# Probabilities out of the copies' way, exps of a quarter ahead of x1, and fewer, reordered first loads in a two-layer convolution attention kernel

## The chip, the cores and the metric

The kernel runs on the 8 cores of one Trainium2 chip, each on its own two of the 16 images, with no traffic between cores. The metric is the time in microseconds of the slowest core. The kernel before takes 656.63 us as the median of 3 runs (656.23 to 656.69).

## The reference

```python
def _L0_conv_ref(x, ...):                       # 64 channels, 64x64 pixels, 8 heads
    q = relu(_bn(_conv(x, wq, 0), ...))         # 1x1
    k = relu(_bn(_conv(x, wk, 1), ...))         # 3x3
    v = _bn(_conv(x, wv, 0), ...)               # 1x1
    kp = (_unfold(k, 3, 1) + pos).reshape(B, heads, cph, 9, H, W)
    attn = softmax((qh * kp).sum(axis=2), axis=2)          # over the 9 taps
    out = (attn[:, :, None] * _unfold(v, 3, 1)).sum(axis=3)
    return relu(_bn(out, ...))

def _L1_conv_ref(x, Wg, bg, Wt, bt, Wp, bp, Ww, bw):
    g_x, theta_x, phi_x = (projections of x to 32 channels)
    f = einsum('bnd,bdm->bnm', theta_x, phi_x)             # 4096 x 4096 per image
    y = einsum('bnm,bmd->bnd', softmax(f, axis=-1), g_x)
    return Ww @ y + bw + x
```

The output is layer 1 applied to layer 0's output.

## The kernel before, in words

A core holds its two images side by side: 64 channels of image 0 on partitions 0 to 63, of image 1 on 64 to 127. Five instruction streams are written by hand, one for each engine, with semaphores between them; what stands in a stream runs in that order.

**Loads.** SyncE (SP) issues the image in 8 chunks of 8 rows (`load`, two DMAs of 297 KB each, one for each half of the partitions; four chunks fit the ring `xw`). ScalarE (ACT) issues nine DMAs of constants ahead of its own work: `weights`, `bn_pos` (batch norm and positions), `headsum_sel`, and the six of `CONSTS1` for layer 1 (L385 to L389).

**Layer 0** works by quarters of the image, `u` = 0 to 3 (16 rows each). TensorE makes q, k and v (L487, L501) into PSUM; ACT evacuates them with batch norm (`finish_q` L403, `evacuate` L396) into the padded tiles `kp` and `vp`, which VectorE (DVE) and GpSimd (POOL) have cleared as wholes (L284, L465). DVE multiplies q by the shifted k (`prod`, L327, nine taps), TensorE sums over the channels of a head (L519). Then comes the softmax over taps, in two halves: DVE maxima (L339) and differences `lsub` (L343), ACT `Exp` into `attn` (L432), DVE sums (L347), reciprocal, product (L354), ACT the fp16 high part (L441), DVE the low part (L358). TensorE spreads a head's weight over its channels with `sel` (L536, L537), DVE multiplies by the shifted v (`av`, L375), POOL adds the nine taps into `acc` (L477), and ACT makes the finished chunk `x1` of 512 pixels (`finish_x1`, L414). There are two chunks to a quarter; in the ACT stream of quarters 1 to 3 the `finish_x1` of the previous quarter's second chunk stands ahead of the two exps. `products` of the next quarter are interleaved with `av`. In the last quarter layer 1's projections start: ACT writes a rounded part `high` (L74, over `kp`), DVE the rest `low` (L82, over `xw`).

**Layer 1** needs theta and phi in several row blocks of the operands `th` and `ph`. SP copies them between partitions: `copy_near` for image 0, six DMAs of 64 KB for each chunk (L104), then six of 512 KB for image 1, the far copies (L688). Both read `high` and `low`. The 16 blocks `g` of 512 query pixels each take 32 tiles `t`: TensorE makes a score tile (L841), ACT its exp into the ring `prob` of 24 slots (L902), TensorE the weighted sums and the sum of weights (L786, L789). POOL adds six probability tiles into one pair (L716, L719: two additions for each `d` = 0 to 4) so that TensorE has fewer ones-products. In the same stream TensorE computes the next block's maxima (L752), which DVE reduces (L915). `project_out` (L798) and `transpose_back` (L807) finish a block.

**Memory.** Both layers allocate from the same start, so layer 1's first tile lies where layer 0's first two, `xw` and `kp`, lay. In the kernel before that tile is `prob`. `FIRST_SLOT` makes the first six exps write slots 18 to 23, beyond `kp`; the seventh writes slot 0, so ACT first waits for the last near copy and for all far copies, which read that memory:

```python
if g == 0 and t == PRING - FIRST_SLOT:
    act.wait_ge(near_in[(CHUNKS - 1) % COPY_SEMS], near_count(CHUNKS - 1))
    act.wait_ge(far_in, 6 * 16)
```

## Time and profile before

| | |
|---|---|
| median of 3 runs | 656.63 us |
| the profiled execution | 656.71 us |
| its span, first to last instruction, slowest core (core 4) | 654.9 us |
| spans of the 8 cores | 651.1 to 654.9 us |
| TensorE busy | 604.1 us (92%) |
| VectorE busy | 491.3 us (75%) |
| GpSimd busy | 448.6 us (69%) |
| ScalarE busy | 323.9 us (49%) |

The time of the profiled execution is its span and 1.8 us around it. All times below are microseconds from the start of the span of the core named, core 4 where none is. Busy TensorE is not TensorE at its peak, since matmuls are pipelined and their ends are modelled. The last column of the windows view but two, PEclk, is the granted TensorE clock as a share of 2.4 GHz.

### The profile page before, as it was taken

Reading aid. Unit: us, or ns where it says so; the run is one execution under the profiler, and the core shown is the slowest. Engines: PE = TensorE matmul, PEld = TensorE weight load, DVE = VectorE, ACT = ScalarE, POOL = GpSimd, SP = SyncE. Lnnn points to the kernel's source line nnn. Section 1 sums busy time; section 2 is a strip of 40 time slices with the busy share of each in tenths; the row PEclk is TensorE's granted clock in tenths of the full one; section 3 lists DMA queues with packets and bytes.
Section 4 is the critical chain, followed back from the end, with each engine's and each line's share of the span. In section 5 each row is a group of like instructions: output and inputs, shape, how many; then the busy total and the mean of one; then the engine's idle time right before and its main releaser. Section 6 shows DMA issues by size and latency. Waiting matters only on the chain.

```text
span 654.9 us, 10845 instructions; the slowest of 8 cores (651.1 to 654.9 us)
## 1 busy us (share of the span) xinstructions
PE 604.1 (92%) x4146; PEld 337.1 (51%) x4146; DVE 491.3 (75%) x780; ACT 323.9 (49%) x608; POOL 448.6 (69%) x225
## 2 busy tenths in 40 slices
PE   3899979685898999999999999999999999999996
PEld 1334445353665555555555555565555555555432
DVE  3379898797897677777778777777777777787454
ACT  2131311303124566565665666666665665656763
POOL 5006647293923879889797898978989797897900
PEclk9899989797896999999999999999999999999999
DMA  8031100001455000000000000000000000000000
GB/s 196 17 75 39 39 2 2 1 3 36 99 125 129 1 1 8 10 2 9 1 9 1 10 9 2 8 1 9 10 1 9 1 9 9 1 9 1 10 8 9
DMA packets 7427, 14.99 MB, mean 23 GB/s; under 512 B 2032, under 2 KB 2320, under 8 KB 7184
## 3 DMA queue, kind: packets, MB, share of 16 engines
q1 hardware_dynamic: 6176, 13.26, 8.9%
q10 hardware_dynamic: 1200, 1.05, 0.7%
q8 instruction: 33, 0.54, 0.3%
q14 instruction: 18, 0.15, 0.1%
HBM read 5.91 MB, written 2.10 MB: 12 GB/s over the span
## 4 chain that ended last, share of the span: by engine, by line
PE 69%; DVE 2%; SPq 2%; DMA 1%; ACT 1%; issue 1%; ACTq 0%; DVEq 0%
PE ps L786 25%; PE ps L841 21%; PE ps L752 17%; PE ps L798 2%; DMA ph<-xw 1%; SPq L688 1%; PE ps L807 1%; PE ps L761 1%; DVE av L375 1%; SPq L104 1%; PE ps L59 1%; ACT prob L902 1%; DVE tmax L915 0%; PE ps L789 0%; DVE lsum L347 0%
## 5 line engine op out<-in xcount | busy, mean ns | idle before, releaser
L915 DVE TENSOR_REDUCE tmax<-ps 128x1 f32<-128x512 f32 x512 | 316.7, 683 | 97.4 <-PE ps L752 97.3
L902 ACT ACTIVATE prob<-ps 128x512 f32<-128x512 f32 x512 | 262.4, 615 | 133.2 <-PE ps L841 130.8
L716 POOL TENSOR_TENSOR sums<-prob 128x1024 f32<-128x1024 f32 x75 | 177.8, 2371 | 58.8 <-DVE sum_last L929 38.2
L841 PE MATMUL ps<-th,ph 100*128 100x512 f32 x512 | 214.8, 424 | 3.4 <-ACT prob L902 3.1
L752 PE MATMUL ps<-ph,th 96*128 96x512 f32 x512 | 210.1, 411 | 3.4 <-DVE av L375 1.4
L719 POOL TENSOR_TENSOR sums<-sums,prob 128x1024 f32<-128x1024 f32 x75 | 179.2, 2389 | 23.4 <-ACT prob L902 14.9
L786 PE MATMUL ps<-prob,gt 128*32 128x512 f32 x1024 | 168.8, 603 | 0.0
L841 PEld LDWEIGHTS ps<-th,ph 100*128 100x128 f32 x512 | 97.4, 191 | 97.0 <-issue 64.4
L789 PE MATMUL ps<-sums,ones 128*32 128x512 f32 x256 | 121.7, 598 | 0.0
L752 PEld LDWEIGHTS ps<-ph,th 96*128 96x128 f32 x512 | 99.3, 194 | 23.2 <-issue 3.4
L477 POOL TENSOR_TENSOR acc<-acc,av 128x512 f32<-128x512 f32 x56 | 71.3, 1273 | 11.6 <-DVE av L375 4.3
L786 PEld LDWEIGHTS ps<-prob,gt 128*32 128x32 f32 x1024 | 34.9, 109 | 81.2 <-issue 48.3
L477 POOL TENSOR_TENSOR acc<-av 128x512 f32<-128x512 f32 x8 | 10.2, 1273 | 79.0 <-DVE av L375 48.8
L536 PE MATMUL ps<-attn_hi,sel 128*128 128x128 f16 x288 | 40.7, 232 | 20.2 <-DVE attn_lo L358 18.5
L501 PE MATMUL ps<-xw,weights 128*64 128x512 f32 x224 | 57.4, 629 | 0.2
L375 DVE TENSOR_TENSOR av<-ps,vp 128x512 f32<-128x512 f32 x72 | 46.4, 687 | 8.8 <-PE ps L537 7.8
L536 PEld LDWEIGHTS ps<-attn_hi,sel 128*128 128x128 f16 x288 | 29.0, 104 | 42.6 <-DVE attn_lo L358 22.0
L327 DVE SCALAR_TENSOR_TENSOR prod<-kp,pos,ps 128x1024 f32<-128x1024 f32 x36 | 45.5, 1275 | 4.2 <-PE ps L519 2.4
L537 PE MATMUL ps<-attn_lo,sel 128*128 128x128 f16 x288 | 40.3, 231 | 0.0
L789 PE MATMUL ps<-prob,ones 128*32 128x512 f32 x64 | 32.1, 626 | 0.0
L519 PE MATMUL ps<-prod,headsum_sel 128*32 128x128 f32 x576 | 24.1, 290 | 7.2 <-DVE prod L327 7.2
L537 PEld LDWEIGHTS ps<-attn_lo,sel 128*128 128x128 f16 x288 | 30.1, 105 | 0.7 <-issue 0.7
(71 smaller groups left out, 363.8 us busy)
## 6 DMA issues: line engine op xcount, KB each, us to landing
xw<-in_x SPq DMA_DIRECT2D x16, 297.0 KB, 5.1
out_dram<-osb SPq DMA_DIRECT2D x16, 128.0 KB, 2.3
th<-kp SPq DMA_DIRECT2D x16, 64.0 KB, 2.0
ph<-kp SPq DMA_DIRECT2D x16, 64.0 KB, 2.0
th<-kp SPq DMA_DIRECT2D x2, 512.0 KB, 5.5
ph<-kp SPq DMA_DIRECT2D x2, 512.0 KB, 9.0
headsum_sel<-in_headsum_sel ACTq DMA_DIRECT2D x1, 544.0 KB, 10.7
th<-xw SPq DMA_DIRECT2D x8, 64.0 KB, 2.0
```

Source lines behind the costliest of these rows:

```text
L477: nc.gpsimd.tensor_tensor(acc[:, n % 2, :], first_term, av[:, slot, :], ALU.add).then_inc(av_free, 2 if t == 1 else 1)
L501: mm = nc.tensor.matmul(ps[C * i:C * i + C, CONV, :].rearrange("p (a b) -> p a b", b=W), wk[:, s, :] if kind == "k" else wv, xw[:, c % X_R ...
L536: nc.tensor.matmul(out, sel[:, grp, :], attn_hi[:, t, :], start=True, stop=False)
L537: mm = nc.tensor.matmul(out, sel[:, grp, :], attn_lo[:, t, :], start=False, stop=True)
L716: nc.gpsimd.tensor_tensor(sums[:, d], a, b, ALU.add).then_inc(four_added, 1)
L719: nc.gpsimd.tensor_tensor(sums[:, d], sums[:, d], c, ALU.add).then_inc(six_added, 1)
L752: nc.tensor.matmul(ps[:, ring_bank("slot", n), :], th[j][0:KR, q0:q0 + P], ph[j][0:KR, (k // 4) * CH:(k // 4 + 1) * CH], start=True, stop= ...
L786: nc.tensor.matmul(ps[CI * (t % 3):CI * (t % 3) + CI, SUMS, :], gt[:, t, g // CHUNKS * CI:(g // CHUNKS + 1) * CI], prob[:, prob_slot(g, t) ...
L789: nc.tensor.matmul(ps[KR:P, SUMS, :], ones[:], z, start=(s == 0), stop=(s == STEPS - 1)).then_inc(pv_done, 1)
L841: nc.tensor.matmul(ps[:, n % SCORE_BANKS, :], ph[j][0:KR + ROWS, t * P:(t + 1) * P], th[j][0:KR + ROWS, cols], start=True, stop=True).then ...
L902: nc.scalar.activation(prob[:, prob_slot(g, t), :], ps[:, (MT * g + t) % SCORE_BANKS, :], ACT.Exp).then_inc(exp_done, 1)
L915: nc.vector.tensor_reduce(tmax[:, m % 2, k % 4, k // 4:k // 4 + 1], ps[:, ring_bank("slot", n), :], AX_X, ALU.max).then_inc(max_free, 1)
```

## The change

It does three things.

1. **Memory of layer 1.** `ysb`, `osb`, `sum_last`, three of the five pairs of sums (`sums_late`, d = 2 to 4) and an unused tile `rest` now lie where `xw` and `kp` lay; `prob` starts behind the last byte that a copy reads. The ACT wait at the seventh exp is gone and `FIRST_SLOT` with it. The wait for the copies now stands at POOL ahead of the first sum that goes to `sums_late` (block 0, d = 2) and at ACT ahead of the first `copy_sums`, after block 0.
2. **Order on ACT.** In quarters 1 to 3 the two exps stand ahead of `finish_x1`.
3. **First loads.** ACT issues two DMAs, `bn_pos` first and then one of `weights` and `headsum` together (295 KB). The six constants of layer 1 are one tensor (263 KB), issued by SP behind the second chunk of the image; `sel` (524 KB) goes on SP behind the fourth. The clearing of `kp` and `vp` is cut to the border (two small memsets each). The scaling of `sel` on DVE moves from ahead of the first products to behind the differences of quarter 0, and TensorE's wait for it to the first spread.

```diff
+REST = 17920 // 4
...
-        self.const = {name: sb(name, shape) for name, shape in CONSTS1.items()}
+        widths = [n for _, n in CONSTS1.values()]
+        self.consts = sb("consts", [P, sum(widths)])
...
-        weights = sb("weights", [P, 2 * K + 2, C])
+        weights_headsum = sb("weights_headsum", [P, (2 * K + 2) * C + 64])
...
-            for c in range(X_RING):
-                load(c)
+            load(0)
+            load(1)
+            sp.dma_start(both.consts[:], consts["consts"]).then_inc(both.consts1_in, 16)
+            load(2)
+            load(3)
+            sp.dma_start(sel_f[:], consts["sel"]).then_inc(sel_in, 16)
...
-            nc.vector.memset(kp[:], 0.0).then_inc(zeroed, 1)
+            nc.vector.memset(kp[:, 0:HP:HP - 1, :], 0.0).then_inc(zeroed, 1)
+            nc.vector.memset(kp[:, 1:H + 1, 0:WP:WP - 1], 0.0).then_inc(zeroed, 1)
...
-            dve.wait_ge(sel_in, 16)
-            nc.vector.tensor_scalar(sel[:], sel_f, 1.0 / SPLIT, None, ALU.mult).then_inc(sel_ready, 1)
             dve.wait_ge(bn_step, 8 + K)
...
+                if u == 0:
+                    dve.wait_ge(sel_in, 16)
+                    nc.vector.tensor_scalar(sel[:], sel_f[:], 1.0 / SPLIT, None, ALU.mult).then_inc(sel_ready, 1)
                 for h in range(2):
                     dve.wait_ge(exp_ready, 2 * u + h + 1)
...
-            act.dma_start(weights[:], consts["weights"]).then_inc(weights_in, 16)
             act.dma_start(bn_pos[:], consts["bn_pos"]).then_inc(bn_in, 16)
-            act.dma_start(headsum_sel[:], consts["headsum_sel"]).then_inc(sel_in, 16)
-            for name in CONSTS1:
-                act.dma_start(both.const[name][:], consts[name]).then_inc(both.consts1_in, 16)
+            act.dma_start(weights_headsum[:], consts["weights"]).then_inc(weights_in, 16)
...
                 if u == 0:
                     evacuate("v", 1)
-                else:
-                    finish_x1(2 * u - 1)
                 for h in range(2):
                     act.wait_ge(sub_ready, 2 * u + h + 1)
                     nc.scalar.activation(attn[:, :, halves[h]], lsub[:, :, halves[h]],
                                          ACT.Exp).then_inc(exp_ready, 1)
+                if u > 0:
+                    finish_x1(2 * u - 1)
...
-            nc.gpsimd.memset(vp[:], 0.0).then_inc(zeroed, 1)
+            nc.gpsimd.memset(vp[:, 0:HP:HP - 1, :], 0.0).then_inc(zeroed, 1)
+            nc.gpsimd.memset(vp[:, 1:H + 1, 0:WP:WP - 1], 0.0).then_inc(zeroed, 1)
...
+        ysb = sb("ysb", [P, CH])
+        osb = sb("osb", [P, CH])
+        sum_last = sb("sum_last", [P, CH])
+        sums_late = sb("sums_late", [P, SIXES - 2, 2, CH])
+        sb("rest", [P, REST])
         prob = sb("prob", [P, PRING, CH])
...
-        sums = sb("sums", [P, SIXES, 2, CH])
+        sums_early = sb("sums_early", [P, 2, 2, CH])
...
-            return (MT * g + t + FIRST_SLOT) % PRING
+            return (MT * g + t) % PRING
...
+                    if g == 0 and d == 2:
+                        pool.wait_ge(near_in[(CHUNKS - 1) % COPY_SEMS], near_count(CHUNKS - 1))
+                        pool.wait_ge(far_in, 6 * 16)
...
             def copy_sums(f):
+                if f == 0:
+                    act.wait_ge(near_in[(CHUNKS - 1) % COPY_SEMS], near_count(CHUNKS - 1))
+                    act.wait_ge(far_in, 6 * 16)
...
-                    if g == 0 and t == PRING - FIRST_SLOT:
-                        act.wait_ge(near_in[(CHUNKS - 1) % COPY_SEMS], near_count(CHUNKS - 1))
-                        act.wait_ge(far_in, 6 * 16)
```

On ACT, at the end of quarter 0 and the softmax of quarter 1, the stream stood like this before (`xb` is x1, `attn` the exps, `ps` q):

```order
L396 ACTIVATE vp<-ps,shift,inv 128x8x64
L414 ACTIVATE xb<-acc,shift,inv 128x512
L432 ACTIVATE attn<-lsub 128x9x64 x2
L403 ACTIVATE ps<-ps,shift,inv 128x512
L396 ACTIVATE kp<-ps,shift,inv 128x8x64
L403 ACTIVATE ps<-ps,shift,inv 128x512
L441 ACTIVATE attn_hi<-attn 128x9x64 x2
```

and now so:

```order
L404 ACTIVATE vp<-ps,shift,inv 128x8x64
L438 ACTIVATE attn<-lsub 128x9x64 x2
L422 ACTIVATE xb<-acc,shift,inv 128x512
L411 ACTIVATE ps<-ps,shift,inv 128x512
L404 ACTIVATE kp<-ps,shift,inv 128x8x64
L411 ACTIVATE ps<-ps,shift,inv 128x512
L449 ACTIVATE attn_hi<-attn 128x9x64 x2
```

The x1 of the previous quarter went behind both exps; nothing else in the quarter moved.

On DVE, between the constants and the sums of quarter 0's softmax, before:

```order
L304 TENSOR_TENSOR w_out<-ps,w_out 1x64
L307 TENSOR_SCALAR sel<-headsum_sel 128x1024
L327 SCALAR_TENSOR_TENSOR prod<-kp,pos,ps 128x1024 x9
L339 TENSOR_REDUCE lmax<-ps 128x64 x2
L343 TENSOR_TENSOR lsub<-ps,lmax 128x9x64 x2
L347 TENSOR_REDUCE lsum<-attn 128x64 x2
```

and now:

```order
L314 TENSOR_TENSOR consts<-ps,consts 1x64
L335 SCALAR_TENSOR_TENSOR prod<-kp,pos,ps 128x1024 x9
L347 TENSOR_REDUCE lmax<-ps 128x64 x2
L351 TENSOR_TENSOR lsub<-ps,lmax 128x9x64 x2
L355 TENSOR_SCALAR sel<-sel_f 128x1024
L358 TENSOR_REDUCE lsum<-attn 128x64 x2
```

The scaling of `sel` moved over the nine products, the maxima and the differences.

On SP, the first loads are now in this order (before, sixteen image loads stood together, and none of the constants was on SP):

```order
L272 DMA xw<-in_x 64x2x594 x4
L277 DMA consts<-in_consts 128x514
L272 DMA xw<-in_x 64x2x594 x4
L280 DMA sel_f<-in_sel 128x1024
L272 DMA xw<-in_x 64x2x594 x8
```

Four image DMAs are two chunks; the constants now wait behind two chunks, and chunks 2 and 3 behind the constants.

## Rows read from the trace of the kernel before

**Rows 1.** The page: chain that ended last, by engine.
```profile
PE 69%; DVE 2%; SPq 2%; DMA 1%; ACT 1%; issue 1%; ACTq 0%; DVEq 0%
```
**Rows 2.** Windows: stretch, length, busy time of PE, PEld, DVE, ACT, POOL (instructions), PEclk, DMA.
```profile
246.50:614.00 367.50, 367.50 (x2197) 208.95 (x2198) 284.62 (x490) 229.96 (x450) 313.23 (x134) 1.00 0.03 6
```
**Rows 3.** Timeline of the start: start, length, engine, line, operation [idle before <-releaser].
```profile
1.62 0.63 ACTq L387 DMA_DIRECT2D headsum_sel<-in_headsum_sel  x1
...
5.49 0.19 DVE L283 TENSOR_SCALAR veps<-bn_pos 128x4 f32<-128x4 f32 x1 [5.49 <-DMA bn_pos<-in_bn_pos]
...
6.51 3.69 DVE L284 MEMSET kp<- 128x4356 f32 x1 [0.83 <-issue]
...
10.44 1.28 ACT L407 ACT_TABLE_LOAD   x1 [10.44 <-issue]
...
10.92 1.98 PE L487 MATMUL ps<-xw,weights 128*64 128x512 f32 x4 [10.92 <-DMA xw<-in_x]
```
**Rows 4.** Tile `xw`, the second DMA of chunk 0: issue and time to landing.
```profile
L267 SPq DMA_DIRECT2D xw<-in_x x1: 618/618/618, 1.6 to 1.6; - x1
...
DMA to landing us min/median/max: 9.2/9.2/9.2
```
**Rows 5.** Tile `xw`, the two DMAs of chunk 4, with no other loads queued.
```profile
L267 SPq DMA_DIRECT2D xw<-in_x x2: 595/602/608, 38.8 to 39.5; - x2
...
DMA to landing us min/median/max: 3.8/4.2/4.5
```
**Rows 6.** Windows: the first loads up to the first matmul (last columns PEclk, DMA share, GB/s).
```profile
2.00:10.90 8.90, 0.00 (x0) 0.01 (x1) 3.87 (x2) 0.46 (x1) 7.33 (x3) 1.00 0.95 213
```
**Rows 7.** Timeline around the first products and the softmax of quarter 0.
```profile
25.04 0.78 ACT L396 ACTIVATE kp<-ps,shift,inv 128x512 f32<-128x512 f32 x1 [4.72 <-PE ps L501]
...
25.66 0.69 DVE L307 TENSOR_SCALAR sel<-headsum_sel 128x1024 f16<-128x1024 f32 x1
...
43.39 1.41 DVE L343 TENSOR_TENSOR lsub<-ps,lmax 128x576 f32<-128x576 f32 x2
...
44.89 2.24 DVE L347 TENSOR_REDUCE lsum<-attn 128x64 f32<-128x576 f32 x2
```
**Rows 8.** Waits in 66 to 160: who <- whom, us in total, times, longest.
```profile
DVE lsum L347 <- ACT attn L432: 6.0, 3, 2.5
ACT attn_hi L441 <- DVE attn L354: 5.5, 3, 3.1
```
**Rows 9.** Timeline of the softmax of quarter 1.
```profile
77.03 1.41 DVE L343 TENSOR_TENSOR lsub<-ps,lmax 128x576 f32<-128x576 f32 x2
78.82 0.81 ACT L414 ACTIVATE xb<-acc,shift,inv 128x512 f32<-128x512 f32 x1 [9.26 <-POOL acc L477]
...
80.24 2.18 DVE L347 TENSOR_REDUCE lsum<-attn 128x64 f32<-128x576 f32 x2 [1.80 <-ACT attn L432]
```
**Rows 10.** Timeline of ACT at the start of layer 1, first and seventh exp.
```profile
201.18 0.60 ACT L902 ACTIVATE prob<-ps 128x512 f32<-128x512 f32 x1 [0.89 <-PE ps L841]
...
207.83 1.57 ACT L902 ACTIVATE prob<-ps 128x512 f32<-128x512 f32 x3 [1.83 <-DMA ph<-xw]
```
**Rows 11.** Windows of core 4, behind that wait.
```profile
208.70:215.40 6.70, 6.70 (x24) 2.79 (x23) 2.77 (x4) 2.98 (x6) 4.72 (x2) 0.50 0.00 0
```
**Rows 12.** Windows of core 5, the same stretch.
```profile
208.70:215.40 6.70, 6.29 (x35) 3.46 (x35) 5.04 (x9) 5.07 (x11) 6.41 (x4) 1.00 0.00 0
```
**Rows 13.** Cores: span and mean clock of core 5.
```profile
core 5: 652.5 us, clock 0.970
```
**Rows 14.** Timeline of ACT on core 5: first and seventh exp.
```profile
202.59 0.60 ACT L902 ACTIVATE prob<-ps 128x512 f32<-128x512 f32 x1 [0.88 <-PE ps L841]
...
208.52 2.07 ACT L902 ACTIVATE prob<-ps 128x512 f32<-128x512 f32 x4 [1.06 <-PE ps L841]
```
**Rows 15.** Windows: the stretch in which DVE's reductions pace the maxima.
```profile
185.00:198.00 13.00, 11.44 (x55) 8.15 (x53) 12.89 (x23) 1.66 (x3) 0.90 (x1) 1.00 0.68 147
```
**Rows 16.** The page: costliest groups, POOL's additions of six probability tiles.
```profile
L719 POOL TENSOR_TENSOR sums<-sums,prob 128x1024 f32<-128x1024 f32 x75 | 179.2, 2389 | 23.4 <-ACT prob L902 14.9
```

More of the change, by code:

```diff
@@ L58, in project @@
     pe.wait_ge(both.x1_ready, c + 1)
-    nc.tensor.matmul(both.ps[:, both.proj_bank(c), :], both.const["w_proj"][:], both.xb[:, c * CH:(c + 1) * CH],
+    nc.tensor.matmul(both.ps[:, both.proj_bank(c), :], both.const["w_proj"], both.xb[:, c * CH:(c + 1) * CH],
                      start=True, stop=True).then_inc(both.proj_mm, 1)
@@ L67, in project_g @@
     nc.tensor.matmul(both.ps[:, c // 2 % 2, col:col + 2 * CI], both.xb[:, p0:p0 + P],
-                     both.const["w_g"][:], start=True, stop=True).then_inc(both.g_mm, 1)
+                     both.const["w_g"], start=True, stop=True).then_inc(both.g_mm, 1)
 def high_part(nc, act, both, c):
@@ L121, in sem @@
             return ctx.enter_context(nc.semaphore(name))
-        self.const = {name: sb(name, shape) for name, shape in CONSTS1.items()}
+        widths = [n for _, n in CONSTS1.values()]
+        self.consts = sb("consts", [P, sum(widths)])
+        ends = [sum(widths[:i + 1]) for i in range(len(widths))]
+        self.const = {name: self.consts[0:rows, end - n:end] for (name, (rows, n)), end in
+                      zip(CONSTS1.items(), ends)}
         self.xb = sb("xb", [P, HW])
@@ L454, in _ @@
                 else:
-                    act.wait_ge(both.consts1_in, 16 * len(CONSTS1))
+                    act.wait_ge(both.consts1_in, 16)
                     for c in range(6):
@@ L544, in _ @@
             fill(6)
-            pe.wait_ge(both.consts1_in, 16 * len(CONSTS1))
-            nc.tensor.matmul(ps[:, 2, 0:C], both.const["g_bias_at"][:], both.const["w_out"][0:CI, 0:C],
+            pe.wait_ge(both.consts1_in, 16)
+            nc.tensor.matmul(ps[:, 2, 0:C], both.const["g_bias_at"], both.const["w_out"][0:CI, 0:C],
                              start=True, stop=True).then_inc(both.w_out_mm, 1)
-            pe.wait_ge(sel_in, 16)
             pe.wait_ge(both.w_out_ready, 1)
@@ L606, in layer1_attention, with sums @@
         gt = sb("gt", [P, MT, 2 * CI])
-        sums = sb("sums", [P, SIXES, 2, CH])
-        sum_last = sb("sum_last", [P, CH])
+        sums_early = sb("sums_early", [P, 2, 2, CH])
         tmax = both.tmax
         nmax = both.nmax
-        ysb = sb("ysb", [P, CH])
         rz = sb("rz", [P, 4, 1])
-        osb = sb("osb", [P, CH])
+        def sums(d):
+            return sums_early[:, d] if d < 2 else sums_late[:, d - 2]
         SCORE_BANKS, SUMS, RING = 3, 6, (3, 4, 5, 7)
@@ L649, in layer1_attention @@
         SLOTS = 4 * CHUNKS
-        FIRST_SLOT = 18
         LOW_AFTER_SLOT = (7, 15)
@@ L715, in _ @@
                     pool.wait_ge(exp_done, MT * g + 2 + 6 * d + 4)
-                    nc.gpsimd.tensor_tensor(sums[:, d], a, b, ALU.add).then_inc(four_added, 1)
+                    nc.gpsimd.tensor_tensor(sums(d), a, b, ALU.add).then_inc(four_added, 1)
                     pool.wait_ge(exp_done, MT * g + 2 + 6 * d + 6)
                     pool.wait_ge(four_added, n + 1)
-                    nc.gpsimd.tensor_tensor(sums[:, d], sums[:, d], c, ALU.add).then_inc(six_added, 1)
+                    nc.gpsimd.tensor_tensor(sums(d), sums(d), c, ALU.add).then_inc(six_added, 1)
         @block.tensor
@@ L780, in weighted_sum @@
                         pe.wait_ge(six_added, SIXES * g + d + 1)
-                    z = sums[:, d, half, :]
+                    z = sums(d)[:, half, :]
                 else:
@@ L798, in project_out @@
                     mm = nc.tensor.matmul(ps[:, bank, i * (C + 1):(i + 1) * (C + 1)],
-                                          ysb[:, i * P:(i + 1) * P], w_out[:], start=True, stop=True)
+                                          ysb[:, i * P:(i + 1) * P], w_out, start=True, stop=True)
                 mm.then_inc(out_mm, 1)
@@ L942, in add_six @@
                 dve.wait_ge(exp_done, MT * g + 2 + 6 * d + 4)
-                nc.vector.tensor_tensor(sums[:, d], a, b, ALU.add).then_inc(four_added, 1)
+                nc.vector.tensor_tensor(sums(d), a, b, ALU.add).then_inc(four_added, 1)
                 dve.wait_ge(exp_done, MT * g + 2 + 6 * d + 6)
                 dve.wait_ge(four_added, SIXES * g + d + 1)
-                nc.vector.tensor_tensor(sums[:, d], sums[:, d], c, ALU.add).then_inc(six_added, 1)
+                nc.vector.tensor_tensor(sums(d), sums(d), c, ALU.add).then_inc(six_added, 1)
             def normalize(f):
@@ L1017, in lay_out @@
     wv[0:C, 0] = a["L0_conv_wv"][:, :, 0, 0].T
-    z["weights"] = np.concatenate([wq, wk_rows, wv], axis=1)
+    weights = np.concatenate([wq, wk_rows, wv], axis=1)
     bn = np.stack([np.stack([a[f"L0_conv_{n}_{s}"] for n in "qkvo"], axis=-1)
@@ L1032, in lay_out @@
             sel[16 * grp + head, grp, ch] = 1
-    z["headsum_sel"] = np.concatenate([headsum.reshape(P, -1), sel.reshape(P, -1)], axis=1)
+    z["weights"] = np.concatenate([weights.reshape(P, -1), headsum.reshape(P, -1)], axis=1)
+    z["sel"] = sel
     z["w_proj"] = np.zeros((P, P), f)
@@ L1050, in lay_out @@
     z["g_bias_at"][:, KR] = a["L1_conv_bg"]
+    parts = [z.pop(name) for name in CONSTS1]
+    z["consts"] = np.concatenate([np.pad(part, ((0, P - len(part)), (0, 0))) for part in parts], axis=1)
     return z
```

17 lines of the change are left out of this document (9 added, 8 removed).

## The prediction

> **What bounds the kernel now.** I read the chain of waits first, for the engine that holds the end [rows 1]: TensorE carries 69% of it, no other engine more than 2%. Then the windows. From 246.5 to 614 TensorE is busy without a gap at full clock [rows 2]; POOL, the next in line, is busy 313.2 of 367.5 us. None of the edits removes TensorE work there, so whatever is won must be won before this stretch, and then it reaches the end in full. So I read the first 215 us for waits, with the timeline, and asked of each what would be late next. There are three places: the first load, the softmax of quarters 1 to 3, and the seventh exp of layer 1. Last came the table of cores, because the time is that of the slowest one and the cores differ here in a way that matters [rows 11 to 14].
>
> **The first loads.** TensorE begins at 10.9, released by the image [rows 3], namely by the second half of chunk 0, issued at 1.6 and landed 9.2 later [rows 4]. All DMA engines are busy meanwhile (share 0.95, 213 GB/s), and 8.9 us at that rate are 1.9 MB [rows 6], though TensorE needs only 594 KB of image and 267 KB of weights and batch norm to begin. Between them stands `headsum_sel`, 544 KB, issued at 1.6 [rows 3]. After the change 594 + 306 = 900 KB stand ahead. Bounds for when chunk 0 has landed: with nothing else queued, a pair of such DMAs takes from 38.8 to 39.5 + 4.5, that is 5.2 us [rows 5]; begun at 0.7 it would be there at 5.9, which gives 5.0 us. At the other end, only part of `headsum_sel` gets out of the way; 70% of its 544 KB at 213 GB/s is 1.8 us. I take the pair's 5.2 us plus the 306 KB beside it at 213 GB/s (1.4 us): landed at 7.3 or 7.4, a gain of **3.5 us**, nearer the first end, since behind those 306 KB ACT's queue holds nothing that could compete with the chunk.
>
> The Trainium skill (DMA: Bandwidth & Descriptors, Anatomy of one DMA) fits a transfer, on GpSimd's path, as about 2.0 us plus the bytes at 436 GB/s. By that, as an estimate from the page, 900 KB would be in at 4.8 and the gain 6.1 us, the time 2.6 us lower than I forecast; but for the lone pair it gives 3.4 us where the trace has 5.2 [rows 5], so I stay with the row.
>
> What this uncovers: the batch norm chain. It starts when `bn_pos` lands (5.5 now, behind 256 KB of weights; now first in its queue, so not later), and ACT's table load, which now waits until 10.4 for nine issues [rows 3], can follow at once. Even from 5.5 the chain needs about 3.5 us (the table load of 1.28 and a dozen instructions of about 0.2, as the one at 5.49), long before the first evacuation. The border memsets replace whole ones (DVE's 3.69 us, over at 10.2 [rows 3]), beside which the chain waits for ACT anyway: nothing. The constants (263 KB) and chunks 2 and 3 wait behind two chunks; 2.35 MB are ahead of the end of chunk 2, some 13 us at 213 GB/s, and TensorE needs it some 25 us in. `sel` has 40 us. Cost: nothing.
>
> **The scaling of `sel`.** 0.69 us leave the front of the products; but the evacuation that the first product needs ends at 25.82, while the scaling ends at 26.35, so only 0.5 us show. It comes back behind the differences, which end at 44.80; the sums begin at 44.89 [rows 7], so 0.6 us of it are bare. Net **0.1 us lost**.
>
> **Exps ahead of x1.** In quarters 1 to 3 DVE waits for the first exp, 6.0 us in three waits [rows 8]. In quarter 1 the first difference is there at 77.7, but ACT sits at x1, which waits for POOL until 78.8; the exps follow, and the sums begin at 80.24 after 1.80 us of waiting [rows 9]. With the exps first, the first one ends at 78.4, when the second difference ends too: the wait goes whole. What is late next: x1 then starts at 79.0 in place of 78.8, 0.2 us later. Nobody is near it, since the next reader of that chunk is a quarter away. Behind it on ACT come two q and a k evacuation, 2.1 us together, done at about 81.9; the high part then needs DVE's product at 82.1 (now 83.9). ACT now waits 5.5 us in the three quarters for that [rows 8], so it fits with little to spare. In quarter 3 POOL's nine-tap additions bound the rest, but they start with its first `av`, which shifts as well. **6.0 us**, at the low end 5.0 if the tight fit on ACT costs 0.3 us a quarter.
>
> **The seventh exp.** On core 4 it starts 1.83 us after the sixth ended, released by the last far copy [rows 10]. TensorE starves behind it, and then works at half clock from 208.7 to 215.4; ACT does 6 exps or parts of them there, where core 5, at full clock, does 11 [rows 11, 12]. Core 5 began its first exp at 202.59, 1.4 us later than core 4's 201.18, and yet ends its span earlier, at 652.5 against 654.9 [rows 10, 13, 14]. So from the first exp to the end core 4 takes 453.7 and core 5 449.9, though core 5 waits too (1.06 us). Of the difference of 3.8, 0.8 is the longer wait and 3.0 the clock. Without any wait core 5 needs 448.8 from its first exp, so the slowest core ends near 202.6 + 448.8 = 651.4: **3.5 us** less than now, provided that the clock stays up everywhere. Of this the rows say: with DVE's reductions pacing TensorE (12.9 of 13 us busy) the clock was 1.00 [rows 15], and core 5 kept it in spite of a wait. Without a wait ACT and DVE pace the tiles at about 0.65 to 0.7 us each with two matmuls, which is much the same feeding.
>
> What is late next: POOL must wait for the copies ahead of its third pair of sums. It begins after six exps, at 206.0 on core 4's clock of now, and makes four additions of 2.39 [rows 16] first, so it comes to that wait at 215.6, 8 us behind the copies' 207.8. Nothing.
>
> **Sum.** 656.7 of the profiled execution (0.1 above the median of the runs) - 3.5 + 0.1 - 6.0 - 3.5 = **643.8 us**.
>
> **Rivals.**
>
> *The clock falls on some core all the same* (chance 0.12). The tiles are only partly filled with matmuls while ACT paces them, and each core meets the clock at its own moment; two of eight fell before. Then the slowest core keeps the 3.0 us and the time is about 646.8. Against it: six cores kept the clock across a wait.
>
> *Chunk 0 lands no sooner* (0.10). The engines were busy 0.95 of the time [rows 6], so if their time goes to something other than the bytes ahead, 3.5 us go and the time is 647.3. The Trainium skill (same page, Issuing engines are not separate DMA queues) says that DMAs of all issuing queues run on the same 16 engines and interleave; moving constants from one queue to another then saves nothing by itself. The busy share agrees. What speaks against this rival is that order changes too: `headsum_sel` now comes after the chunk, not beside it.
>
> *POOL becomes the bound* (0.03; this one ends slower). `prob` and the sums move to other addresses, and no row shows POOL adding there. It does 150 additions of 2.39 us [rows 16] and is busy 85% of the steady stretch [rows 2], so it sets the pace once an addition takes over 2.39 x 367.5 / 313.2 = 2.80 us. Beyond that each 0.01 us costs 1.5 us; the whole gain of 12.9 is spent at 2.89, and at 2.95 us the time would be some 666. Against it: the additions keep shape, type and engine.
>
> *The change doesn't do what it says*: the seventh exp could still be held, by the ring or the banks. With neither full after six tiles I give this 0.02, at the price of that term, so 647.3; and 0.03 for a better outcome than my range (the clock full from the first tile too, and the loads at their best).
>
> **How the numbers follow.** The forecast itself has 0.70. Its terms run from 1.8 to 5.0 and 5.0 to 6.0, so 642 to 646.5; the first two rivals add 646.8 and 647.3. A measurement of this kernel tells 0.2%, 1.3 us, from no change. A range of 641 to 648 holds the forecast and the first two rivals, and leaves out both of them together. Faster 0.95: all cases but POOL's and a small remainder; within 0.2%: 0.02; slower 0.03.
>
> **What would show it.** TensorE's first matmul near 7.4 and ACT's table load before it; the first products 4 us earlier; the sums L358 waiting for no exp in quarters 1 to 3; the first exp of layer 1 some 9.4 us earlier, and the seventh directly behind the sixth; granted clock 1.00 on every core in the 10 us after the seventh exp. Wrong would be a first matmul after 9, a wait of the high part for ACT's q work, a stretch at 0.50 behind the seventh exp, or POOL's additions over 2.8 us.

## The result, and the profile after

The changed kernel takes **653.32 us** (median of 4 runs, 652.87 to 653.61) against 656.66 for the kernel before beside it (656.23 to 657.20): a ratio of 0.9944, 95% interval [0.9928, 0.9960]. It is faster, as forecast, but by 3.3 us where the prediction had 12.9, and 653.3 lies above its range. The profiled execution took 653.42 us. Executions that took longer because the cores of one die had a lower mean clock are left out of every ratio and time below, so that two of four remain for the kernel with padded rows.

The table of cores of the changed kernel comes first:

```profile
core 0: 644.4 us, clock 0.975
core 1: 645.8 us, clock 0.975
core 2: 645.5 us, clock 0.973
core 3: 650.2 us, clock 0.960
core 4: 643.7 us, clock 0.978
core 5: 644.9 us, clock 0.973
core 6: 651.5 us, clock 0.960
core 7: 649.9 us, clock 0.962
```

Five cores end between 643.7 and 645.8. Three, with the lowest mean clock, end 4 to 8 us later, and the metric is theirs. In the kernel before, the cores lay within 3.8 us. In each of the other three runs, too, some cores had a clock of 0.960 to 0.962 and others more; which cores it was differed. The mean span fell by 5.7 us, from 652.7 to 647.0, the slowest only by 3.4.

The prediction's sum went by core 5 of the kernel before: its first exp at 202.59 [rows 14], 9.4 us earlier by the first terms, and 448.8 from there to the end, a span of 642.0. Stage by stage against core 6, the slowest core of the changed kernel (us, worked out from the starts and ends of the instructions in the two traces):

| stretch | core 5 before | forecast | core 6 after | missed by |
|---|---|---|---|---|
| start to first spread of quarter 0 | 51.6 | 48.2 | 51.1 | 2.9 |
| from there to first spread of quarter 3 | 106.6 | 100.6 | 100.6 | 0.0 |
| to the end of the last x1 | 25.9 | 25.9 | 25.9 | 0.0 |
| to the end of the last `low` | 3.8 | 3.8 | 8.8 | **5.0** |
| to the first exp of layer 1 | 14.7 | 14.7 | 15.2 | 0.5 |
| to the start of the 14th exp | 11.1 | 10.0 | 10.4 | 0.4 |
| to the end of the span | 438.8 | 438.8 | 439.5 | 0.7 |

Two rows hold 7.9 of the 9.5 us: the start, and the short stretch between the last x1 and the last `low`, which no term of the prediction touched. Around it the windows of core 6 and core 4 differ (length, busy time of PE, PEld, DVE, ACT, POOL, then PEclk, DMA share, GB/s):

```profile
core 4: us, PE busy (x) PEld busy (x) DVE busy (x) ACT busy (x) POOL busy (x), PEclk, DMA share, GB/s
...
165.00:168.00 3.00, 1.61 (x11) 1.44 (x11) 2.18 (x4) 0.00 (x0) 2.68 (x3) 0.98 0.42 100
168.00:171.40 3.40, 3.40 (x10) 2.17 (x10) 1.69 (x4) 0.69 (x1) 3.00 (x3) 0.51 0.45 106
171.40:175.00 3.60, 3.26 (x22) 2.80 (x21) 3.60 (x7) 0.00 (x0) 3.31 (x3) 1.00 0.43 102
...
core 6: us, PE busy (x) PEld busy (x) DVE busy (x) ACT busy (x) POOL busy (x), PEclk, DMA share, GB/s
...
165.00:168.00 3.00, 1.22 (x16) 0.90 (x16) 2.88 (x5) 0.82 (x1) 2.86 (x3) 1.00 0.43 104
168.00:171.40 3.40, 3.24 (x13) 2.96 (x14) 2.51 (x4) 0.00 (x0) 2.97 (x4) 0.64 0.44 106
171.40:175.00 3.60, 3.60 (x10) 2.28 (x9) 1.55 (x3) 0.69 (x1) 3.31 (x3) 0.50 0.42 100
175.00:178.00 3.00, 3.00 (x13) 2.71 (x12) 2.69 (x5) 1.19 (x2) 1.95 (x3) 0.50 0.46 109
178.00:181.50 3.50, 3.50 (x13) 3.12 (x14) 3.00 (x5) 0.10 (x1) 3.19 (x1) 0.50 0.39 94
181.50:185.00 3.50, 3.50 (x9) 2.28 (x9) 1.69 (x3) 0.63 (x2) 0.00 (x0) 0.50 0.00 0
185.00:188.00 3.00, 3.00 (x16) 2.63 (x16) 2.32 (x4) 0.64 (x1) 0.00 (x0) 0.83 0.18 44
```

Both cores leave a thin stretch (1.61 and 1.22 of 3.00 us busy, TensorE waiting for DVE's last `av`), and on both the clock falls. Core 4 has it back at 171.4. Core 6 stays at half until about 186, although the profile has its TensorE busy without a gap. Cores 3 and 7 do as core 6 does; cores 2 and 5 are at half for about 7 us, and cores 0 and 1 shortly, as core 4. The last `low` comes 8.8 to 8.9 us behind the last x1 on the first three, 5.2 on the next two and 4.0 on the rest. The kernel before has the short fall on every core, with the last `low` 3.8 to 4.0 us behind x1; on its core 4:

```profile
174.40:177.90 3.50, 3.50 (x10) 2.27 (x10) 1.91 (x4) 0.69 (x1) 3.07 (x4) 0.51 0.45 108
```

The timeline of core 6 in its long stretch at half clock (start, length, engine, line, operation, then idle before and its releaser):

```profile
168.16 0.50 PE L769 MATMUL ps<-ph,th 96*128 96x512 f32 x1 [1.39 <-DVE av L386]
...
170.95 2.02 PE L60 MATMUL ps<-xb,consts 128*128 128x512 f32 x2
...
179.45 0.78 PE L769 MATMUL ps<-ph,th 96*128 96x512 f32 x1
180.02 0.52 PE L68 MATMUL ps<-consts,xb 128*128 128x64 f32 x2
180.30 0.77 PE L769 MATMUL ps<-ph,th 96*128 96x512 f32 x1
...
182.90 2.02 PE L60 MATMUL ps<-xb,consts 128*128 128x512 f32 x2
...
186.16 0.48 PE L769 MATMUL ps<-ph,th 96*128 96x512 f32 x1
...
186.62 0.48 PE L769 MATMUL ps<-ph,th 96*128 96x512 f32 x1
...
185.68 0.75 DVE L83 SCALAR_TENSOR_TENSOR xw<-ps,consts,kp 128x512 fp32r<-128x512 f32 x1 [2.16 <-ACT kp L75]
...
206.73 3.54 ACT L919 ACTIVATE prob<-ps 128x512 f32<-128x512 f32 x7 [0.22 <-PE ps L858]
```

One matmul for the maxima (L769) and its piece of g (L68) come every 0.85 us at half clock and every 0.46 at full. The last x1 is ready at 177.6, but the projection L60 that reads it stands behind six such pairs and starts at 182.90; DVE's last `low` L83, which waits for ACT's `high`, ends at 186.4. The clock comes back behind that projection; the projection ahead of it, of the same shape, at 170.95, had not brought it back. The last row is the seventh exp: 0.22 us of idle before it and no DMA as releaser, where core 4 before waited 1.83 [rows 10].

At the start, the timeline of core 6:

```profile
0.73 0.38 ACTq L396 DMA_DIRECT2D bn_pos<-in_bn_pos  x1
1.14 0.45 ACTq L397 DMA_DIRECT2D weights_headsum<-in_weights  x1
1.62 1.28 ACT L415 ACT_TABLE_LOAD   x1 [1.62 <-PEq L1078]
...
2.93 2.26 DVE L292 TENSOR_SCALAR veps<-bn_pos 128x4 f32<-128x4 f32 x1 [2.93 <-DMA bn_pos<-in_bn_pos]
...
10.07 1.98 PE L496 MATMUL ps<-xw,weights_headsum 128*64 128x512 f32 x4 [10.07 <-DMA xw<-in_x]
```

The batch norm chain is early, as forecast (`bn_pos` there at 2.93, the table load at 1.62). The first matmul is not: 10.07, and 9.2 to 10.7 over the cores, against 10.3 to 10.9 before. Its releaser is still chunk 0. On the mean of the cores the first spread of quarter 0 comes 0.8 us sooner than before (50.5 against 51.3).

In the waits of the quarters (core 6, 58 to 155 us: who waited for whom, us, times, longest) DVE's sums L358 no longer appear, where they had 6.0 us [rows 8], and ACT still waits for DVE ahead of the high part:

```profile
ACT attn_hi L449 <- DVE attn L365: 2.8, 3, 1.9
```

POOL's additions are as long as they were [rows 16], by the page's groups:

```profile
L736 POOL TENSOR_TENSOR sums_late<-sums_late,prob 128x1024 f32<-128x1024 f32 x45 | 107.5, 2389 | 6.5
```

### The profile page after: what moved, and what is told of

The parts are those of the page before. It is cut to its first block, busy times and chain, and to the rows that moved or that the text cites. A ratio compares the mean times of both kernels' runs of the same rounds, so it can differ in the third digit from the quotient of the medians.

```text
span 651.5 us, 10844 instructions; the slowest of 8 cores (643.7 to 651.5 us)
## 1 busy us (share of the span) xinstructions
PE 609.8 (94%) x4146; PEld 342.1 (53%) x4146; DVE 490.0 (75%) x781; ACT 324.0 (50%) x608; POOL 445.3 (68%) x226
## 4 chain that ended last, share of the span: by engine, by line
PE 83%; DVE 10%; issue 2%; ACT 2%; DMA 1%; SPq 0%; DVEq 0%; ACTq 0%
PE ps L803 24%; PE ps L858 21%; PE ps L769 19%; PE ps L510 6%; DVE av L386 2%; PE ps L815 2%; PE ps L528 2%; PE ps L545 2%; DVE tmax L932 2%; DVE prod L335 2%; PE ps L546 1%; DVE lsum L358 1%; DMA xw<-in_x 1%; PE ps L824 1%; PE ps L778 1%
## 5 line engine op out<-in xcount | busy, mean ns | idle before, releaser
L769 PE MATMUL ps<-ph,th 96*128 96x512 f32 x512 | 214.7, 420 | 2.3 <-DVE av L386 1.4
L803 PE MATMUL ps<-prob,gt 128*32 128x512 f32 x1024 | 167.0, 598 | 0.0
L733 POOL TENSOR_TENSOR sums_early<-prob 128x1024 f32<-128x1024 f32 x30 | 71.2, 2372 | 62.3 <-DVE sum_last L946 36.9
L769 PEld LDWEIGHTS ps<-ph,th 96*128 96x128 f32 x512 | 101.3, 198 | 22.1 <-DVE tmax L932 2.9
L736 POOL TENSOR_TENSOR sums_late<-sums_late,prob 128x1024 f32<-128x1024 f32 x45 | 107.5, 2389 | 6.5
L733 POOL TENSOR_TENSOR sums_late<-prob 128x1024 f32<-128x1024 f32 x45 | 106.8, 2373 | 0.2
L736 POOL TENSOR_TENSOR sums_early<-sums_early,prob 128x1024 f32<-128x1024 f32 x30 | 71.6, 2386 | 14.0 <-ACT prob L919 11.7
L486 POOL TENSOR_TENSOR acc<-av 128x512 f32<-128x512 f32 x8 | 10.2, 1272 | 76.3 <-DVE av L386 49.8
L806 PE MATMUL ps<-sums_early,ones 128*32 128x512 f32 x128 | 60.9, 599 | 0.0
L806 PE MATMUL ps<-sums_late,ones 128*32 128x512 f32 x128 | 60.7, 598 | 0.0
L510 PE MATMUL ps<-xw,weights_headsum 128*64 128x512 f32 x224 | 59.5, 649 | 0.2
L545 PE MATMUL ps<-attn_hi,sel 128*128 128x128 f16 x288 | 40.4, 231 | 15.2 <-DVE attn_lo L369 13.3
```

Source lines behind the costliest of these rows:

```text
L486: nc.gpsimd.tensor_tensor(acc[:, n % 2, :], first_term, av[:, slot, :], ALU.add).then_inc(av_free, 2 if t == 1 else 1)
L510: mm = nc.tensor.matmul(ps[C * i:C * i + C, CONV, :].rearrange("p (a b) -> p a b", b=W), wk[:, s, :] if kind == "k" else wv, xw[:, c % X_R ...
L545: nc.tensor.matmul(out, sel[:, grp, :], attn_hi[:, t, :], start=True, stop=False)
L733: nc.gpsimd.tensor_tensor(sums(d), a, b, ALU.add).then_inc(four_added, 1)
L736: nc.gpsimd.tensor_tensor(sums(d), sums(d), c, ALU.add).then_inc(six_added, 1)
L769: nc.tensor.matmul(ps[:, ring_bank("slot", n), :], th[j][0:KR, q0:q0 + P], ph[j][0:KR, (k // 4) * CH:(k // 4 + 1) * CH], start=True, stop= ...
```

## The experiments

Ratios are to runs of the kernel before on the same chip. The diffs show the lines that matter; `...` marks what is left out. No experiment leaves part of the computation out; those with fillers add matmuls into a PSUM bank whose result nobody reads.

**The three parts alone, each on the kernel before.** First the memory part:

```diff
+        ysb = sb("ysb", [P, CH])
...
+        sb("rest", [P, REST])
         prob = sb("prob", [P, PRING, CH])
...
-                    if g == 0 and t == PRING - FIRST_SLOT:
-                        act.wait_ge(near_in[(CHUNKS - 1) % COPY_SEMS], near_count(CHUNKS - 1))
```

> The kernel before with the memory part of the change alone (prob behind what the copies read, no wait at the seventh exp). My forecast's term for it was 3.5 us, so 653.2, with the seventh exp directly behind the sixth and the granted clock 1.00 on every core in the 10 us behind it. If the clock still falls there on some core, 656. Layer 0 is not touched, so TensorE's half-clock stretch in the projections near 175 should stay the short one of before on every core.

Measured: 654.35 us, ratio 0.9955 [0.9937, 0.9973], some 3.0 us; spans of 650.0 to 652.6. On core 4, which had fallen to 0.50 behind the wait [rows 11], the windows now say:

```profile
208.00:215.00 7.00, 7.00 (x39) 4.24 (x37) 6.08 (x11) 5.21 (x12) 6.71 (x4) 1.00 0.00 0
```

The seventh exp's term holds, in mechanism and, within the interval (1.8 to 4.1 us), in size: on every core that exp follows the sixth within 0.2 us. In the projections the short fall of before stays on every core, as expected. Then the exps alone:

```diff
                 if u == 0:
                     evacuate("v", 1)
-                else:
-                    finish_x1(2 * u - 1)
...
+                if u > 0:
+                    finish_x1(2 * u - 1)
```

> The kernel before with the two exps ahead of x1 alone. The forecast's term was 6.0 us: 650.7, with the last chunk of layer 0 about 6 us sooner on every core. The theory that the change lost its gain to TensorE's clock in the projection stage, because that stage now meets the clock at another moment, expects the last low part to follow the last x1 by 8.8 us on some cores where it is 4 us on others, and 653 to 656. The rival, that the time was lost by another part of the change, expects 4 us on all cores and 650.7.

Measured: 655.24 us, ratio 0.9971 [0.9958, 0.9985], 1.9 us where the term was 6.0. Yet on the mean of the cores the three quarters take 100.4 us in place of 106.0: some 5.5 us are won there, and more than half of them given back. The cores, and the windows of the slowest:

```profile
core 3: 645.8 us, clock 0.978
core 4: 652.2 us, clock 0.962
...
core 7: 653.1 us, clock 0.962
```

```profile
171.40:175.00 3.60, 3.60 (x12) 2.38 (x10) 1.50 (x3) 0.54 (x1) 3.31 (x3) 0.50 0.45 109
175.00:178.00 3.00, 3.00 (x11) 2.68 (x11) 2.52 (x4) 0.15 (x1) 2.71 (x3) 0.50 0.45 109
178.00:181.50 3.50, 3.50 (x14) 3.05 (x13) 3.32 (x6) 1.28 (x2) 2.59 (x2) 0.50 0.43 105
```

It is the same long stretch at half clock, on cores 1, 4 and 7, with the last `low` 8.9 us behind the last x1 (5.3 on the others, 3.9 before). So the exps' part brings it by itself, without the loads or the memory. Last the loads alone (all of that part; the diff has its first lines):

```diff
+            act.dma_start(weights_headsum[:], consts["weights"]).then_inc(weights_in, 16)
...
+            load(0)
+            load(1)
+            sp.dma_start(both.consts[:], consts["consts"]).then_inc(both.consts1_in, 16)
```

> The kernel before with the loads part alone (fewer and reordered first loads, border memsets, the scaling of sel moved). The forecast's term was 3.4 us net: 653.3. The traces of the change show the first matmul only about 1 us sooner, so by that 655 to 656.5; the first image DMA should land later than in the kernel before (6.5 to 7.8 against 5.1 to 6.0).

Measured: ratio 0.9976 [0.9962, 0.9990], 1.6 us; the first matmul at 8.8 to 10.6, and the first image DMA in at 6.4 to 7.7, later than before, as expected. The last `low` comes 3.8 to 4.0 us behind the last x1 on every core, and so it did with the memory part: neither of the two brings the long stretch.

**Is it the clock?** The changed kernel with 15 fillers, each of 512 columns in fp16, in the last quarter: one after each spread from the tenth on, six after the last one.

```diff
+            def filler(bank):
+                nc.tensor.matmul(ps[:, bank, :], sel[:, 0, :], sel[:, 0:4, :].rearrange("p g n -> p (g n)"),
+                                 start=True, stop=True)
...
+                    if last and i >= 9:
+                        filler(0)
...
+            for _ in range(6):
+                filler(0)
             pe.wait_ge(av_ready, 2 * TAPS * QUARTERS)
```

> The change with filler matmuls (fp16, 512 columns, into an unused PSUM bank, never read): one after each of the last nine spreads of quarter 3 and six more after the last one. They keep TensorE fed where layer 0 ends and the projections begin. The clock theory expects no core at half clock through the projections, the last low part 4 us behind the last x1 on all cores, and 646.5 to 648. The rival, that the slow cores wait for a copy or for DVE there and the clock is only the effect, expects those cores as slow as without the fillers, 653 or more.

Measured: **645.64 us** (645.03 to 646.45), ratio 0.9824 [0.9806, 0.9843]. The windows of core 6:

```profile
165.00:168.00 3.00, 3.00 (x17) 2.03 (x16) 2.19 (x4) 0.00 (x0) 2.58 (x3) 1.00 0.46 109
168.00:171.40 3.40, 3.40 (x21) 2.65 (x19) 3.16 (x7) 0.69 (x1) 3.10 (x3) 1.00 0.40 96
171.40:175.00 3.60, 3.10 (x20) 2.64 (x18) 3.60 (x8) 0.03 (x1) 3.25 (x3) 1.00 0.47 113
175.00:178.00 3.00, 2.96 (x16) 2.09 (x15) 2.75 (x6) 2.43 (x4) 2.15 (x1) 1.00 0.38 89
178.00:181.50 3.50, 3.05 (x18) 2.54 (x16) 3.50 (x7) 0.00 (x0) 1.35 (x1) 1.00 0.46 110
```

More work on TensorE, and 7.7 us less, better than either expectation: the thin stretch is filled, the clock stays at 1.00, and the last `low` comes 2.7 us behind the last x1 on every core. All spans lie within 640.7 to 643.2. The rival in the expectation, a wait for a copy or for DVE of which the clock is only the effect, would have left 653 or more; it falls.

Another rival is that fillers are simply a gain of their own, whatever the change does. So the same fillers went into the kernel before:

> The kernel before with the fillers of w1_warm (nine in the last spreads of quarter 3, six behind them), without any part of the change. It tells how much of w1_warm's gain is the cure of a stretch that the change brought about, and how much the fillers give by themselves. If the first: the kernel before has no long half-clock stretch there, only the short one near 175, which delays its last low part by about 1.2 us (3.9 behind the last x1 in place of 2.7), and its end waits for the far copies: 655 to 656.7. If the fillers help by themselves in another way, 650 or less.

Measured: ratio 0.9968 [0.9956, 0.9979], 2.1 us. There, too, the last `low` comes only 2.7 us behind x1, but the exps then meet the copies, as this row of core 2's timeline shows:

```profile
207.72 2.56 ACT L911 ACTIVATE prob<-ps 128x512 f32<-128x512 f32 x5 [2.51 <-DMA ph<-xw]
```

On cores 0, 3 and 5 the clock is at half for 14 to 17 us from 190 or 192 on besides, so the 2.1 us need not be all that fillers can give by themselves. In the stage itself they take 1.2 us where the fall was short (3.9 to 2.7) and 6.1 where it was long (core 6, 8.8 to 2.7). By these two the larger part of the 7.7 us is what the change had lost.

Do they matter for where they stand, or only for their number? The same fifteen at the beginning of the last quarter:

```diff
+                if last:
+                    for _ in range(6):
+                        filler(0)
...
-                    if last and i >= 9:
+                    if last and i < 9:
                         filler(0)
```

> The change with the same fifteen fillers at the other end of quarter 3: six ahead of its first spread, one after each of its first nine spreads. The clock theory expects the clock to be up at the start of the quarter and the projections again at half clock on some cores, 650 to 653.5. If any shift or any extra feeding in the quarter would do, 646 as w1_warm.

Measured: 648.92 us, ratio 0.9880 [0.9865, 0.9896], between the two expectations. All cores fall to half clock near 167 and are back by 175, with the last `low` 5.5 us behind x1. So the place matters, some 3.3 us of it; but the long stretch is gone from every core as well, which a mere place next to the thin stretch doesn't explain.

The traces order this. In the profiled executions of six kernels (before, changed, the three parts alone, the early fillers) the clock falls once in this stage on each of the eight cores. What goes with the length of the fall is when it begins, counted back from the end of that core's last x1 (worked out from the granted clock and ACT's instructions):

| fall begins ahead of the end of the last x1 by | at half clock for | cores |
|---|---|---|
| 7.5 to 8.0 us | short, as on core 4 above | all 25: before, memory and loads parts, one of the changed kernel |
| 8.65 to 8.8 us | 17 us on six, short on two | five of the changed kernel, three of the exps' part |
| 9.0 to 9.5 us | about 7 us | all 15: two of the changed kernel, five of the exps' part, the early fillers |

The exps' part moves the fall out of the first group, and the early fillers move all of it into the third. The order is no experiment: nothing else was held fixed while the moment was moved, and what brings the clock back was not tested.

**What are the loads worth?** Memory and exps on the kernel before, with the fillers of the first such run, so the changed kernel with fillers less its loads part:

> w1_warm without the loads part: the kernel before with the memory part, the exps ahead of x1 and the fillers. Its distance to w1_warm (645.6) is what the loads part is worth when no half-clock stretch blurs it. The forecast's term was 3.4 us, so 649.0; what the traces of the change show of the first matmul is about 1 us, so 646.5 to 647.

Measured: 647.14 us, ratio 0.9852 [0.9820, 0.9883]; first matmul at 10.4 to 11.2. Against 645.64 the loads part is worth 1.5 us. The two ratios' intervals overlap, but the 1.6 of the part alone agrees.

**Why no sooner?** The three that follow stand on the changed kernel with fillers. One theory was that rows of 88 bytes make `bn_pos` slow for all behind it; so its rows were padded to 512 bytes:

```diff
-        bn_pos = sb("bn_pos", [P, 4 * 4 + 2 * K])
+        bn_pos = sb("bn_pos", [P, 128])
```

> w1_warm with the 88 bytes a partition of bn_pos padded to 512. The load term of the forecast (3.5 us) came to about 1 us. Theory: the 128 rows of 88 bytes, now first in their queue, slow all DMA engines in the first 3 us, so that the image begins late; with rows of 512 bytes the second half of chunk 0 lands at 8 to 8.5 in place of 9.1 to 10.5, and the time is 644.0 to 644.8. Rival: the start is slow because eight cores begin to read at once, or for another reason that no order changes: landing and time as w1_warm, 645.6.

Measured: 645.57 and 645.86 us, ratio 0.9831 [0.9810, 0.9852]; the second half of chunk 0 lands at 8.8 to 10.0, against 8.6 to 10.2 with short rows. The Trainium skill (DMA: Bandwidth & Descriptors, Specifications) gives 512 bytes as the smallest transfer at full rate, below which the DMA engine reads, modifies and writes; in this place the runs show no gain from keeping to it. The theory that the short rows are the cause falls. Next, the weights ahead of `bn_pos` on ACT's queue:

```diff
+            act.dma_start(weights_headsum[:], consts["weights"]).then_inc(weights_in, 16)
             act.dma_start(bn_pos[:], consts["bn_pos"]).then_inc(bn_in, 16)
-            act.dma_start(weights_headsum[:], consts["weights"]).then_inc(weights_in, 16)
```

> w1_warm with the weights ahead of bn_pos on ACT's queue, as in the kernel before. If the image's slow start (its first half lands at 5.7 to 7.8, in the kernel before at 5.1 to 6.0) comes from bn_pos standing first, the first half lands at 5.1 to 6.0 again and the first matmul comes at 8 or sooner; time 644.5. Otherwise the landing stays and the time is 645.6.

Measured: 644.50 us (644.45 to 644.96), ratio 0.9811 [0.9785, 0.9837]; first matmul at 7.8 to 8.8. That is 1.1 us less than the changed kernel with fillers, and the two sets of times do not meet (645.03 to 646.45 there). The first half of chunk 0 lands at 5.1 to 6.2 again. DMA issues (KB of 1024 bytes, so that 288.0 are the 295 KB of the change; us to landing), windows from 2 to 4 us and the first matmul on core 6, first of the changed kernel, then of this one:

```profile
weights_headsum<-in_weights ACTq DMA_DIRECT2D x1, 288.0 KB, 7.6
...
2.00:3.00 1.00, 0.00 (x0) 0.00 (x0) 0.07 (x1) 0.91 (x1) 1.00 (x1) 1.00 0.66 32
3.00:4.00 1.00, 0.00 (x0) 0.00 (x0) 1.00 (x1) 0.00 (x0) 1.00 (x1) 1.00 0.81 109
```

```profile
weights_headsum<-in_weights ACTq DMA_DIRECT2D x1, 288.0 KB, 2.7
...
2.00:3.00 1.00, 0.00 (x0) 0.00 (x0) 0.00 (x0) 0.91 (x1) 1.00 (x1) 1.00 0.84 275
3.00:4.00 1.00, 0.00 (x0) 0.00 (x0) 0.00 (x0) 0.00 (x0) 1.00 (x1) 1.00 1.04 249
...
8.78 1.98 PE L496 MATMUL ps<-xw,weights_headsum 128*64 128x512 f32 x4 [8.78 <-DMA xw<-in_x]
```

With 11 KB of `bn_pos` first, the DMA engines are busy 0.66 and 0.81 of these two microseconds and move 32 and 109 GB/s; with the weights first they move 275 and 249. The weights are also issued 0.4 us sooner so (0.73 in place of 1.14), which may be part of the difference. `bn_pos` itself lands later, at 5.3 to 6.5, at no cost: on every core the first evacuation still waits 1.8 to 2.8 us for TensorE behind the batch norm chain. The last one puts the halves of chunk 0 on two queues, with the weights behind the first:

```diff
+            sp.dma_start(xw[0:C, 0], x_rows[:, :, 0:CR + 1, :]).then_inc(x_in[0], 16)
+            sp.dma_start(weights_headsum[:], consts["weights"]).then_inc(weights_in, 16)
...
+            act.dma_start(xw[C:P, 0], x_rows[:, :, 1:CR + 2, :]).then_inc(x_in[0], 16)
             act.dma_start(bn_pos[:], consts["bn_pos"]).then_inc(bn_in, 16)
```

> w1_warm with chunk 0 on two queues: its first half and then the weights on SP, its second half and then bn_pos on ACT. In the first 4 us of the change the image runs at about 100 KB a us alone on its queue, half of what it runs at later. If a queue of its own is what starts slowly, two queues side by side bring chunk 0 in by 6 to 7.5 and the first matmul, which then waits for the weights, by 8: 644.5 or less. If the cores or the memory are slow at first whatever the queue, the first matmul stays between 8.8 and 10.3 and the time 645 to 646.

Measured: 646.53 us, ratio 0.9840 [0.9809, 0.9871]. Chunk 0 is in at 6.3 to 9.4, but the weights at 7.7 to 11.1, and the first matmul comes at 7.8 to 11.1; the time is above both expectations. The Trainium skill (DMA: Bandwidth & Descriptors, Issuing engines are not separate DMA queues) says that the DMAs of all issuing engines run on the same 16 DMA engines and interleave. The run agrees: with the same bytes on other queues the last of them is in no sooner. Another order within a queue, in the experiment before this one, did shorten the wait.

**A version beyond both.** Two more things on the changed kernel with fillers. First, fillers between the last maxima ahead of layer 1 and its first exps, where TensorE works at half clock as well:

```diff
+            pe.wait_ge(low_ready, CHUNKS - 1)
             for n in range(SLOTS, SLOTS + LEAD):
                 if n == SLOTS + ROW_AFTER + 1:
+                    for _ in range(4):
+                        filler()
                     max_row(0)
                 max_slot(n)
+                filler()
+            for _ in range(3):
+                filler()
```

> w1_warm with fillers also where the clock still falls once on every core, between the last maxima of block 0 and its first exps: one behind each of the eight leading maxima of block 1, four ahead of the transposes and three behind (fp16, 512 columns, into the bank of the weighted sums before it is used). Clock theory: the first six exps at 0.65 to 0.7 us in place of 0.85, the half-clock stretch of 6.8 us gone, 644.0 to 644.8. Rival: fillers stand in the way of the maxima that DVE waits for: 645.6 or more.

Measured: 644.95 us, ratio 0.9818 [0.9801, 0.9836]. The seventh exp starts 2.9 us behind the first where it was 4.6, but the first comes 0.2 us later behind the last `low` (15.4 in place of 15.2). On core 4, the slowest of the profiled execution, the clock falls already at 186, ahead of these fillers, and the first exp comes 17.3 behind the last `low`. 0.7 us are left. Then these fillers together with the weights ahead of `bn_pos`:

> The change with the 15 fillers of quarter 3, the fillers ahead of the first exps of layer 1, and the weights ahead of the batch norm values. If the two gains are worth the same together as apart (0.7 for the second set of fillers, 1.1 for the order of the loads, both measured from 645.6), the time is 643.8, with the first matmul at 7.8 to 8.8 and granted clock 1.00 from about 152 to the end on most cores. If the start only moves the phase in which each core meets the clock, one of the two gains is lost and the time is 644.5 to 645.

Measured: **643.40 us** (642.98 to 644.11), ratio 0.9802 [0.9778, 0.9826], all spans within 638.9 to 641.4. Within the noise the two gains add up (643.8 expected). It beats both kernels.

## Why the prediction was wrong

- **Exps ahead of x1, 6.0 us: right for the quarters.** The sums wait for no exp, the quarters take the 100.6 us that were forecast on core 6 (100.1 on the mean of the cores, 106.0 before), and the tight fit on ACT held.
- **The seventh exp, 3.5 us: right in mechanism, measured at 3.0.** It follows the sixth on every core, and the clock is 1.00 behind it; POOL's wait for the copies costs nothing (on core 6 its third pair starts at 216.4, straight behind the second). The first rival, a fall of the clock behind this exp, did not come about.
- **The first loads, 3.5 us: this term of the sum was mis-sized.** Measured at 1.5 (the loads removed from the kernel with fillers) and 1.6 (the loads alone). The sum took chunk 0 to land at 7.4, as a lone pair plus 306 KB at 213 GB/s; it landed at 9.1 to 10.5 over the cores, and the first matmul was after 9, which the prediction had named as the sign of an error. Part of it is the order that the change chose: with `bn_pos` behind the weights the chunk lands at 7.7 to 8.7. The rate of 213 GB/s came from a stretch in which large transfers ran from the beginning; it doesn't hold for these first microseconds with `bn_pos` in front (32 and 109 GB/s on core 6). The 13 us that the prediction has for 2.35 MB at 213 GB/s should be 11; nothing hung on it. `sel`'s 0.1 us is too small to be seen beside this.
- **What failed outright: "whatever is won must be won before this stretch, and then it reaches the end in full".** The 6 us that the quarters gained did not reach the end. The prediction looked at the granted clock only behind the seventh exp, took its rival on the clock from there, and costed everything between the last quarter and layer 1 as a stage that moves without changing. But there TensorE leaves a thin stretch, and the clock falls in the kernel before too, on all cores for a short time, so that the last `low` comes 3.8 to 4.0 us behind the last x1 everywhere. With the exps moved, three of eight cores stay at half clock through the whole stage and lose 5.0 us. Shown: the exps' part alone does it; fillers in the thin stretch take it away and bring the time to 645.64; the fillers alone, without the change, give 2.1. That 645.64 is within 0.2 of the forecast plus the 2.0 us by which the loads were mis-sized is in part luck: the fillers also take 1.1 us from this stage that the forecast had left in it (2.7 for 3.8), and the 0.5 and 0.7 us below stand against that.
- **Why it shows in every run.** The cores run the same code, but not at the same moment, and not all fall into the long stretch: in the profile three did. In each of the other three runs some cores have the low mean clock of those three (0.960 to 0.962), from which I infer the long stretch there too. As the slowest core sets the time, a loss that meets three cores costs as much as one that meets all.
- **The small rest.** Of the 0.5 us between the last `low` and the first exp some 0.3 come with the loads part: with that part alone the stretch is 15.2 us on every core, before and with the memory part alone 14.7 to 14.9. Why is open. The 0.7 us from the 14th exp to the end go with a fall of the clock at the end of the span: on the five cores where it comes 6.4 to 6.8 us ahead of the end, the last row of the table is 439.2 to 439.5, on the three where it comes 3.4 to 3.9 ahead, 438.9.
- **Open:** what decides between the short, the middle and the long stretch. The moment of the fall goes with it, in the table above, but was not isolated.

## What to carry to other kernels

A gain that moves a later stage in time must be re-costed through that stage: where TensorE's work is thin ahead of a dependent chain, read the granted clock of every core there, and price the case that some core keeps half clock through all of it, because the slowest core sets the time. A few filler matmuls in the thin place are a cheap experiment, and can be the remedy: here 15 of them were worth 7.7 us on the changed kernel, whose gain without them was 3.3. For the first loads, take the rate from a stretch that begins as the new one will begin, and put the large transfer that the first matmul needs ahead of the small one.

## What the runs showed of the hardware

- TensorE stayed at half clock for 17 us (about 169 to 186 on core 6) while the profile had it busy without a gap, with a 96x512 matmul and two 128x64 ones every 0.85 us; it rose behind a 128x512 fp32 projection, though another of that shape, at 170.95, had not raised it. The Trainium skill (TensorE: Matmul & The Clock Gate, Part 1: The HAM clock gate) says that a gate lets the full clock through or half of it by how busy the array has been recently. The two levels agree: the granted clock in the traces is 0.50 or 1.00 throughout, and a window between them, as 0.64, is a mean. The profile's busy time alone does not tell the stretch at 0.50 from the one at 1.00 (3.60 of 3.60 us on core 6, 3.26 of 3.60 on core 4).
- With a DMA of 11 KB at the head of ACT's queue the DMA engines of core 6 moved 32 and 109 GB/s in the third and fourth microsecond, against 275 and 249 with 288 KB at the head, and the first matmul came about 1.1 us later on the mean of the cores (9.6 against 8.5, both with fillers). Longer rows for it changed nothing. Why the order has this effect is open.
